# Row moments taken where the rows are made, in a transformer block chain on one core

## What was changed

A class `Moments` issues bn_stats for a row tile and, later, the bn_aggr that belongs to it. `wide_attention`, `short_attention` and `decoder_ffn` call it on DVE for every tile that they have added to. Fifteen of the 20 calls of `normalise` (the twelve of the four decoder layers, the decoder's last one, the one ahead of the cross-attention and the one ahead of the experts) get `measured=True` and skip bn_stats and bn_aggr; they begin with the mean square. A new phase ahead of the layer loop takes the moments for the first layer's first normalisation. In the non-causal self-attention each "y" job on DVE also adds its rows to T.X, and the phase that added T.Y to T.X goes.

```diff
 # wide_plan
         if g % 4 == 0 and g:
             spread([("y", g // 4 - 1, i) for i in range(TB // 2)], 8, 14)
+            spread([("moment", g // 4 - 1, i) for i in range(TB)], 14, n)
...
-    plan += [("y", G // 4 - 1, i) for i in range(TB // 2)]
+    plan += [("moments", m) for m in range(G // 4 - 1)]
+    for i in range(TB // 2):
+        plan += [("y", G // 4 - 1, i)] + [("moment", G // 4 - 1, 2 * (i - 1) + t) for t in range(2) if i]
+    plan += [("moment", G // 4 - 1, TB - 2 + t) for t in range(2)] + [("moments", G // 4 - 1)]
     return plan
...
 # wide_attention, DVE
                     release(dve.tensor_tensor(rows, bank(job)[:, :].rearrange("p (t d) -> p t d", d=D), rows, ALU.add), job)
+                    if add_to:
+                        consumed(dve, job)
+                        total = add_to(job[1], 2 * job[2])
+                        dve.tensor_tensor(total, total, rows, ALU.add).then_inc(s["added"], 1)
+                elif what == "moment":
+
+                    b, i = job[1:]
+                    if add_to:
+                        dve.wait_ge(s["added"], (b * TB + i) // 2 + 1)
+                    else:
+                        consumed(dve, ("y", b, i // 2))
+                    rows = (add_to or out_rows)(b, i - i % 2)
+                    moments.start(dve, b * TB + i, rows[:, i % 2, :])
+                elif what == "moments":
+
+                    for i in range(TB):
+                        moments.finish(dve, job[1] * TB + i)
...
 # cross_plan
+        if done >= 6:
+            plan.append(("moment", done - 6))
+            measured = done - 5
+    rest = [("moment", i) for i in range(measured, TT)]
+    return plan + [("y", 2 * quads - 2)] + rest[0:-2] + [("y", 2 * quads - 1)] + rest[-2:]
...
 # short_attention, DVE
+                elif what == "moment":
+
+                    consumed(dve, ("y", i // 2))
+                    moments.start(dve, i, out_rows(i // TB, i % TB - i % 2)[:, i % 2, :])
+                    if i:
+                        moments.finish(dve, i - 1)
+                    if i == TT - 1:
+                        moments.finish(dve, i)
...
+class Moments:
+
+
+    def __init__(self, T, made):
+        self.T, self.made, self.order = T, made, []
+
+    def start(self, dve, i, rows):
+        dve.bn_stats(self.T.bn[:, i, :], rows).then_inc(self.made, 1)
+        self.order.append(i)
+
+    def finish(self, dve, i):
+        dve.wait_ge(self.made, self.order.index(i) + 1)
+        dve.bn_aggr(self.T.mv[:, i, :], self.T.bn[:, i, :])
...
 # normalise
-                for i in tiles:
-                    dve.bn_stats(T.bn[:, i, :], rows(i)).then_inc(s["stats"], 1)
-                for i in tiles:
-                    dve.wait_ge(s["stats"], i + 1)
-                    dve.bn_aggr(T.mv[:, i, :], T.bn[:, i, :]).then_inc(s["stats_all"], 1)
-                dve.wait_ge(s["stats_all"], (part + 1) * half)
+                if not measured:
+                    for i in tiles:
+                        dve.bn_stats(T.bn[:, i, :], rows(i)).then_inc(s["stats"], 1)
+                    for i in tiles:
+                        dve.wait_ge(s["stats"], i + 1)
+                        dve.bn_aggr(T.mv[:, i, :], T.bn[:, i, :]).then_inc(s["stats_all"], 1)
+                    dve.wait_ge(s["stats_all"], (part + 1) * half)
...
 # decoder_ffn, DVE
                     dve.tensor_tensor(rows(k), T.ring[k % 2][:, 0:D], rows(k), ALU.add).then_inc(s["down_done"], 1)
+                    dve.wait_ge(s["down_done"], k + 1)
+                    moments.start(dve, k, rows(k))
+                    if k:
+                        moments.finish(dve, k - 1)
+            moments.finish(dve, B * NH * 4 - 1)
...
 # decoder, ahead of the layer loop
+        with phase(nc, "first_moments", "moments") as (block, s):
+            moments = Moments(T, s["moments"])
+
+            @block.vector
+            def _(dve):
+                for i in range(TT):
+                    moments.start(dve, i, T.Y[:, i, :])
+                for i in range(TT):
+                    moments.finish(dve, i)
...
 # level_one_attention
             wide_attention(nc, tag, T, K, False, tokens, w, False, 0.25,
-                           lambda b, i: stream[:, b * TB + i:b * TB + i + 2, :])
-        if not cross:
-            with phase(nc, "s1_add", "added") as (block, s):
-                @block.vector
-                def _(dve):
-                    for i in range(TT):
-                        dve.tensor_tensor(T.X[:, i, :], T.X[:, i, :], T.Y[:, i, :], ALU.add)
+                           lambda b, i: stream[:, b * TB + i:b * TB + i + 2, :],
+                           add_to=lambda b, i: T.X[:, b * TB + i:b * TB + i + 2, :])
```

More of the change, by code:

```diff
@@ L607, in wide_plan, with wide_attention @@
     plan += late + [job for _, job in waiting] + [("n", G - 1, NH - 1)]
-    plan += [("y", G // 4 - 1, i) for i in range(TB // 2)]
+    plan += [("moments", m) for m in range(G // 4 - 1)]
+    for i in range(TB // 2):
+        plan += [("y", G // 4 - 1, i)] + [("moment", G // 4 - 1, 2 * (i - 1) + t) for t in range(2) if i]
+    plan += [("moment", G // 4 - 1, TB - 2 + t) for t in range(2)] + [("moments", G // 4 - 1)]
     return plan
-def wide_attention(nc, tag, T, K, rope, tokens, w, causal, scale, out_rows, loads=()):
+def wide_attention(nc, tag, T, K, rope, tokens, w, causal, scale, out_rows, loads=(), add_to=None):
     G = B * HEADS // 4
@@ L637, in wide_attention @@
              "heads_raw cleared heads_cleared loaded swap_k swap_q chain_k chain_q hi0 hi1 stack0 stack1 split shift_made "
-             "shift00 shift01 shift10 shift11 rows_made turned inverse normal")
+             "shift00 shift01 shift10 shift11 rows_made turned inverse normal moments added")
     with phase(nc, tag, names) as (block, s):
@@ L1000, in cross_plan @@
             plan.append(("y", 2 * (done // 4 - 1) + done % 4))
-    return plan + [("y", 2 * quads - 2), ("y", 2 * quads - 1)]
+        if done >= 6:
[3 more added lines that the diff above has]
+    return plan + [("y", 2 * quads - 2)] + rest[0:-2] + [("y", 2 * quads - 1)] + rest[-2:]
 def short_attention(nc, tag, T, K, tokens, ctx, w, scale, out_rows, loads=()):
@@ L1013, in short_attention @@
     names = ("bank_full0 bank_full1 bank_free0 bank_free1 keys_made key_blocks value_blocks scores_full top taken "
-             "exp_done summed inverse normal turned0 turned1 copied0 copied1 loaded")
+             "exp_done summed inverse normal turned0 turned1 copied0 copied1 loaded moments")
     with phase(nc, tag, names) as (block, s):
@@ L1215, in _, with normalise @@
                 sync.wait_ge(s["loaded"], 16 * len(loads))
-def normalise(nc, tag, T, K, rows, count, out, eps, centred, feature_scale=None, write=None, extra=None, loads=()):
-    with phase(nc, tag, "stats stats_all power rstd_made normed normed_act turned0 turned1 taken0 taken1 extra loaded") as (block, s):
+class Moments:
[7 more added lines that the diff above has]
+        dve.bn_aggr(self.T.mv[:, i, :], self.T.bn[:, i, :])
+def normalise(nc, tag, T, K, rows, count, out, eps, centred, feature_scale=None, write=None, loads=(), measured=False):
+    with phase(nc, tag, "stats stats_all power rstd_made normed normed_act turned0 turned1 taken0 taken1 loaded") as (block, s):
         quads = count // 4
@@ L1253, in _ @@
                     dve.tensor_scalar(to(i), rows(i), T.rstd[:, i:i + 1], None, ALU.mult).then_inc(s["normed"], 1)
-            if extra:
-                extra(dve, s["extra"])
         @block.gpsimd
@@ L1332, in decoder_ffn @@
 def decoder_ffn(nc, tag, T, w, rows, loads):
-    with phase(nc, tag, "loaded gate_full0 gate_full1 up_full0 up_full1 silu_done act_done down_full down_done") as (block, s):
+    with phase(nc, tag, "loaded gate_full0 gate_full1 up_full0 up_full1 silu_done act_done down_full down_done moments") as (block, s):
+        moments = Moments(T, s["moments"])
         gate_full, up_full = (s["gate_full0"], s["gate_full1"]), (s["up_full0"], s["up_full1"])
@@ L1572, in tokens @@
                 return T.hT[:, :, b * S:(b + 1) * S]
-            normalise(nc, "norm1", T, K, tile, TT, T.hT, 1e-6, False, (norms[:, 0, :], None))
+            normalise(nc, "norm1", T, K, tile, TT, T.hT, 1e-6, False, (norms[:, 0, :], None), measured=True)
             wide_attention(nc, "self", T, K, True, tokens, w_self, True, 0.25, two_rows, later)
-            normalise(nc, "norm2", T, K, tile, TT, T.hT, 1e-6, False, (norms[:, 1, :], None))
+            normalise(nc, "norm2", T, K, tile, TT, T.hT, 1e-6, False, (norms[:, 1, :], None), measured=True)
             short_attention(nc, "cross", T, K, tokens, lambda b: ctxT[:, b, :, :], w_cross, 0.25, two_rows, last)
-            normalise(nc, "norm3", T, K, tile, TT, T.hT, 1e-6, False, (norms[:, 2, :], None), loads=units)
+            normalise(nc, "norm3", T, K, tile, TT, T.hT, 1e-6, False, (norms[:, 2, :], None), loads=units, measured=True)
```

(27 more changed lines are left out.)

## What the kernel has to compute

```python
x = x + traj(_layernorm(x), ...)
x = x + decoder(_layernorm(x), ctx, seg, ...)      # below
x = x + mixture(_layernorm(x), ...)
x = x + self_attn(_layernorm(x), ...)              # it normalises once more inside, and adds its own residual
x = x + cross_attn(_layernorm(x), ctx, ctx, ...)
x = x + experts(_layernorm(x), ...)

def decoder(x, ...):
    for l in range(4):
        h = rmsnorm(x, n1[l]);  x = x + causal_self_attention(h) @ Wo[l].T + bo[l]
        h2 = rmsnorm(x, n2[l]); x = x + masked_cross_attention(h2, ctx) @ Wo_c[l].T
        h3 = rmsnorm(x, n3[l]); x = x + silu(h3 @ Wg[l].T) * (h3 @ Wu[l].T) @ Wd[l].T
    return rmsnorm(x, nf)

def self_attn(x, ...):          # non-causal
    h = layernorm(x) * gamma + beta
    return x + attention(h) @ w_out + b_out
```

## Where the time went without the edit

| | before |
|---|---|
| time, median of 3 runs | 5055.07 us (5054.34 to 5069.86) |
| profiled execution: its own time / span in the trace | 5045.31 us / 5043.4 us |
| PE busy | 4067.8 us (81%) |
| DVE busy | 2498.9 us (50%) |
| ACT busy | 1540.4 us (31%) |
| POOL busy | 759.7 us (15%) |

### Profiler output for the unedited kernel

One profiled execution on the slowest core, in us unless ns is written; L12 is line 12 of the kernel. 1 busy time (PEld: TensorE's weight loads), 2 busy tenths in 40 slices (PEclk: granted clock), 3 DMA queues, 4 the chain that ended last, 5 costly groups with the idle time before them and its releaser, 6 DMA issues. The chain is left out here.

```text
span 5043.4 us, 51729 instructions
## 1 busy us (share of the span) xinstructions
PE 4067.8 (81%) x18612; PEld 1856.9 (37%) x18612; DVE 2498.9 (50%) x5090; ACT 1540.4 (31%) x2233; POOL 759.7 (15%) x608
## 2 busy tenths in 40 slices
PE   4498889589889689889778888757867999966888
PEld 2233345323345323345423344435441221133444
DVE  5466551466561366552356653264736666462224
ACT  1144431144531144441134532002012444531110
POOL 0242020233020233020223011000011110020000
PEclk8689899779899889899869889979976776686556
DMA  1423100333100233200133200000002221001000
GB/s 37 82 41 53 22 31 1 45 47 49 20 26 14 34 52 46 28 9 31 25 53 54 29 9 31 18 34 0 0 22 27 26 30 18 11 12 41 0 0 17
DMA packets 73614, 141.87 MB, mean 28 GB/s; under 512 B 19845, under 2 KB 26054, under 8 KB 70854
## 3 DMA queue, kind: packets, MB, share of 16 engines
q1 hardware_dynamic: 67142, 129.57, 15.5%
q10 hardware_dynamic: 6210, 8.92, 0.5%
HBM read 43.72 MB, written 4.19 MB: 9 GB/s over the span
## 5 line engine op out<-in xcount | busy, mean ns | idle before, releaser
L849 ACT ACTIVATE dec_probs<-scores 128x1024 f32<-128x1024 f32 (+3 forms) x768 | 607.6, 810 | 657.7 <-PE scores L784 422.7
L896 DVE TENSOR_REDUCE dec_maxima<-ring 128x1 f32<-128x512 f32 (+3 forms) x1280 | 602.7, 524 | 273.4 <-PE ring L752 269.3
L781 PE MATMUL scores<-dec_stack_q,dec_stack_k 97*128 97x512 bf16 (+3 forms) x1536 | 456.4, 366 | 66.5 <-DMA dec_stack_q<-dec_shift_rows 57.8
L896 DVE TENSOR_REDUCE s_maxima<-ring 128x1 f32<-128x512 f32 x512 | 328.0, 685 | 197.3 <-PE ring L752 196.9
L752 PE MATMUL ring<-dec_hi 16*128 16x128 bf16 (+3 forms) x2304 | 270.6, 306 | 141.7 <-DVE dec_maxima L896 112.9
L1262 POOL TENSOR_TENSOR rstd<-mean_square,powers 128x8 f32<-128x8 f32 (+1 forms) x42 | 69.2, 1648 | 2061.9 <-DVE mean_square L1244 1441.3
L800 PE MATMUL heads_ps<-dec_probs,dec_values 128*17 128x512 f32 (+3 forms) x3072 | 369.8, 556 | 0.2
L849 ACT ACTIVATE s_probs<-scores 128x1024 f32<-128x1024 f32 x256 | 257.3, 1023 | 282.4 <-PE scores L781 276.8
L781 PEld LDWEIGHTS scores<-dec_stack_q,dec_stack_k 97*128 97x128 bf16 x1536 | 137.0, 103 | 474.3 <-issue 268.4
L1384 DVE TENSOR_TENSOR dec_probs<-scores,main_rows 128x512 f32<-128x512 f32 x128 | 88.6, 692 | 384.6 <-PE scores L1353 384.6
L889 DVE TENSOR_REDUCE dec_maxima<-ring 128x4 f32<-128x512 f32 x256 | 165.0, 687 | 167.8 <-PE ring L752 167.3
(11 more groups left out here) (427 smaller groups left out, 6112.3 us busy)
## 6 DMA issues: line engine op xcount, KB each, us to landing
dec_stack_q<-dec_parts SPq DMA_DIRECT2D x192, 128.0 KB, 6.5
dec_stack_k<-dec_parts SPq DMA_DIRECT2D x192, 128.0 KB, 7.0
main_rows<-main_rows SPq DMA_DIRECT2D x128, 128.0 KB, 2.3
dec_hi<-dec_parts SPq DMA_DIRECT2D x224, 32.0 KB, 6.1
s_stack_q<-s_parts SPq DMA_DIRECT2D x48, 128.0 KB, 6.5
s_stack_k<-s_parts SPq DMA_DIRECT2D x48, 128.0 KB, 7.1
dec_parts<-in_w_down SPq DMA_DIRECT2D x4, 1024.0 KB, 4.8
dec_stack_q<-in_w_gate SPq DMA_DIRECT2D x4, 1024.0 KB, 4.7
```

The source lines that it names most:

```text
L781: ins = pe.matmul(T.scores[:, unit % 2, u, c0:HALF], T.stack_k[0:ROWS, g % 2, j, i * P:(i + 1) * P], T.stack_q[0:ROWS, g % 2, j, h * HALF ...
L849: act.activation(T.probs[:, n % 2, 2 * a:2 * a + 2, c0:HALF], T.scores[:, unit % 2, :, c0:HALF], ACT.Exp, scale=scale).then_inc(s["exp_don ...
L896: ins = dve.tensor_reduce(T.maxima[:, source, i, j:j + 1], bank(job + (u,))[:, at:at + cols], AX.X, ALU.max, negate=True)
```

## Measured

New time over old: 0.9886, so faster.

The changed kernel takes 5000.12 us (median of 4 runs, 4991.51 to 5006.91) beside 5054.7 us of the kernel before. The ratio is 0.9886, 95% interval 0.9859 to 0.9913, that is 58 us less, 44 to 71 (the two medians lie 54.6 us apart). The forecast was 5025 us, with 5045 to 5003 as its range: the direction was right, the gain is nearly twice the 30 us that were expected.

The account below looks back on a forecast made before the run. Between barriers, DVE's chain of bn_stats and bn_aggr was taken to set a normalisation's time, then ACT's scalings and copies its end. Saved 66 and 6, together 72 us, less 42 given back: 30 us saved, 5025 us, between 5003 and 5045.

Parts of the forecast that it names:

- the heads are serial: In fifteen normalisations, moments delay the first scaling; leaving them out saves 4.3 us in twelve, 4.7 in three: 66 us.
- the sum: The separate phase adding the two streams goes, 5.5 us and the 0.7 before it: 6 us saved.
- the price given back: Moments taken elsewhere cost 42 us in all: in a new phase, behind last output jobs and inside attentions.
- The new phase ahead of the loop: Taking the first moments before the layer loop costs about 7.5 us, twice 3.3 us and a barrier.
- The tails behind the last rows: Unhidden last moments cost 1.7 us per self-attention, 2 per cross-attention, 0.8 per feed-forward; 23 us with the sum's 0.7.
- The delay of PE inside the attentions: Moments in attention bodies may delay PE by some 1.5 us per attention, 12 us over ten with the sum.
- The forecast's way to the other side: Interleaved moments hold up PE by 9 to 10 us in each of ten attentions: 95 us back, about 5105; slower 0.06.

## Looking back

### Why the forecast had the direction and missed the size

**The main cause of the gain is the removal of bn_stats and bn_aggr from the heads of fifteen normalisations, where nothing ran beside them ahead of the first scaling.** With them left out and put nowhere else, the kernel became 76 us faster (interval 53 to 100), and the stretches between the bodies of the phases became 72.6 us shorter. The same work put where the rows are made, with nothing taken away, cost 25 us (9 to 41); 24.8 us of it stand at the ends of phases and in the new phase. Moving the sum of the two streams shortened the stretch between the two attentions by 5.2 us (31.0 to 25.8). Together -72.6 + 24.8 - 5.2 = -53 us; the changed kernel's own stretches gave -50, and its measured gain is 58 us (44 to 71).

**Right: the heads are serial.** The forecast said that eight bn_stats and eight bn_aggr delay ACT by 3.3 us and DVE by 5 us, and that ACT's scalings and copies then set the end. In the changed kernel both start 2.1 us into the phase, instead of 5.4 and 7.1, and ACT then works with hardly a gap. The estimate of 66 us for fifteen heads was a little low: the kernel with the moments left out gave 72.6, 4.8 per head. ACT's wait for the first transposed rows also fell from 1.85 to 0.47 us, as DVE scaled its share 5 us sooner.

**Right: the sum.** Some 6 us less for the phase of its own and 0.7 more at the tail had been forecast; 5.2 net were measured.

**Wrong: the price given back, 42 us.** This is the step that failed: measured, the added work cost 25 us. The parts that were measured one by one make a gain of 53 us where 30 had been forecast; about 17 of the 23 us between are this term, about 6 the heads. It had three parts:
- The new phase ahead of the loop, forecast at 7.5 us, cost 7.0 where the work was only added, and some 9 by the changed kernel's own start (4.2 us later with a head that is 4.9 shorter). That was about right.
- The tails behind the last rows, forecast at 23 us, cost about 18 (24.8 less the 7.0 of the new phase). In cross-attention 2 us had been assumed, because the last output job arrives only 1 us after the one before. But that 1 us is DVE's idle time between the two adds; from add to add it is 1.72 us. So four of the six tiles that are left at the last but one add are measured, at 0.4 us for a tile's bn_stats and bn_aggr, before the last add, which comes only 0.5 us later (2.20 us after the one before it), and two tiles add 1.0 us between the last add and the next phase's start. Behind the feed-forward of the decoder layers 0.8 us had been assumed and 0.4 to 0.7 were paid.
- The delay of PE inside the attentions was an allowance of 1.5 us each, 12 us in ten, with no row behind it, and it was not found. With the work only added, all that lies outside the stretches between the bodies took 3 us less than before on average over the runs (4105.7 beside 4108.3 us, standard error of the difference 6). PE's wait for DVE's maxima in the four causal self-attentions was 112.9 us before and 115.2 after, and over six kernels no longer with the moments (109 to 115) than without (112 to 120). A cross-attention takes 0.6 us more at the same clock, of which 0.5 is the later last add; DVE was still busy only 73.5 of 117.1 us there, while PE was busy 102.2. For a single causal self-attention, 0.6 us at equal clock with a standard error of 0.9, a small delay is not excluded.

The forecast's way to the other side, 95 us lost in the attentions, was thereby far off: the work fell into DVE's waits for PE.

**Not settled: whether anything else saved time.** The stretches between the bodies account for 50 us. The 58 us (44 to 71) rest on four runs of either kernel; beside 17 later runs of the kernel before, whose spans average 5050.7 us, the changed kernel's 4997.5 is 53 us less, with a standard error of 4.5. So no further saving is needed, and none is shown. In the two executions that were traced, the four causal self-attentions were 17 us shorter after, at a granted clock of 0.86 on average against 0.84, where 0.01 is worth 3 us; but over all runs the changed kernel's time outside those stretches is only 3 us shorter, with a standard error of 4.5. Whether shorter heads raise TensorE's clock stays open: in kernels with short heads a causal self-attention averaged 427.1 us against 430.2 with long ones, a difference of 3.1 with a standard error of 2.7.

### What to carry to other kernels

Between barriers, work at the head of a phase costs as much as it delays the engine that sets the phase's end (here 4.8 us of DVE's 6.6), and the same work on the same engine in the phase before costs almost nothing where that engine waits for another; only what depends on the last rows is paid, so price each moved instruction by whether its input is there before the last one arrives. Don't add a safety margin for contention to a price when the rows show idle time between the instructions in question. When bodies vary by several us from layer to layer, compare them at equal granted clock, and read the change from the stretches that repeat.

### What the runs showed of the hardware that was not expected

Some feed-forwards began at a lower clock than others. In the changed kernel, the first four matmuls of the first feed-forward took 3.46 us; timeline of PE:

```profile
737.81 1.28 PE L1338 MATMUL ring<-ident,dec_probs 128*128 128x128 f32 x8 [0.15 <-ACT normed_T L1361]
740.49 3.46 PE L1405 MATMUL scores<-normed_T,dec_stack_q 128*128 128x512 f32 x4 [1.40 <-PEq L80]
743.75 2.12 PE L1405 MATMUL scores<-normed_T,dec_stack_k 128*128 128x512 f32 x4
```

In the kernel before they took 1.95 us:

```profile
747.21 1.95 PE L1353 MATMUL scores<-normed_T,dec_stack_q 128*128 128x512 f32 x4 [1.45 <-PEq L80]
```

Windows over the first 5.2 us of this feed-forward, the changed kernel and then the one before:

```profile
740.40:745.60 5.20, 5.11 (x8) 2.20 (x9) 0.00 (x0) 1.88 (x2) 0.00 (x0) 0.67 0.75 275
```

```profile
747.20:752.40 5.20, 5.19 (x12) 2.37 (x13) 0.69 (x1) 1.85 (x2) 0.00 (x0) 1.00 0.77 284
```

The granted clock is 0.67 there, a mix of its two levels (1.2 and 2.4 GHz), where it was 1.00, full speed, before. Ahead of it PE had idled and then worked only in short transposes in both kernels. It happened in three of four layers of the changed kernel and of the one with the non-causal attention put back, in one layer of the kernel with the sum alone moved, and in none of the kernel before and of those with the work only added or only left out; each time the feed-forward took 171.3 us instead of 169.6. The length of the gap ahead of it doesn't tell them apart: it was 14.3 to 14.5 us with the slow start and 14.5 to 14.6 without it in the two former kernels, 18.1 with it where the sum alone was moved, and 12.8 to 13.1 without it where the moments were left out. What decides it was not found. The Trainium skill, "TensorE: Matmul & The Clock Gate", Part 1, says that the clock has these two levels and follows how busy PE has just been; the two windows (0.67 and 1.00 for the same matmuls) agree with the two levels, and don't show what set them.

The experts' phases vary as well, and the shorter boundary is not the cause. In the changed kernel the boundary ahead of them became 3.9 us shorter (35.5 to 31.6 us), and what follows it 3.9 us longer (428.9 to 432.8). But with the non-causal attention put back the boundary took 31.8 us and what follows 429.2, and with the work only added they took 37.1 and 432.7. The granted clock goes with it: 0.599 in the executions of 429 us, 0.595 in those of 433, 0.577 in the one of 441 (the moments left out).

A single instruction's mean time overstates what moving it is worth: eight bn_stats of 410 ns each take 2.71 us in a row, 0.34 each. The Trainium skill, "Perfetto Trace Analysis", section "Per-instruction lifecycle", says that the reported time runs from the start of execution to the acknowledgement of the write; that neighbours overlap in these rows by some 0.07 us agrees with it.
